# Maxima thirteen tiles ahead, one more convolution part on GpSimd, and a second image replicated from SBUF to SBUF

## Chip, cores and metric

The kernel runs on one NeuronCore of a Trainium2 chip. What counts is the device time of one execution in microseconds (us). Engines are called PE (TensorE), DVE (VectorE), ACT (ScalarE), POOL (GpSimd) and SP (SyncE, here only an issuer of DMAs).

## What is computed

Two images of 128 channels and 32x32 pixels (N = 1024 positions), float32, go through two residual blocks.

```python
# block 1: group norm, then attention in 8 heads of 16 channels
xh = gn(x).reshape(2, 8, 16, 1024)
q, k, v = (einsum('god,bgdn->bgon', W, xh) + bias for W, bias in ...)
attn = softmax(einsum('bgdi,bgdj->bgij', q, k) * 16 ** -0.5, axis=-1)
x = x + proj(einsum('bgij,bgdj->bgdi', attn, v), Wp, bp)
# block 2: group norm, depthwise 7x7 convolution, layer norm over channels, MLP
y = depthwise_conv_7x7(gn(x), conv_w, padding=3) + conv_b
y = (y - mean_c(y)) * rsqrt(var_c(y) + 1e-6) * ln_g + ln_b
x = x + (gelu(y @ w1 + b1) @ w2 + b2)           # 128 -> 512 -> 128
```

## The kernel before, in words

The order of instructions on each engine is written out by hand, and semaphores tie the engines together. Each engine takes its instructions strictly in that order.

**Attention.** The 2 x 8 heads are numbered t = 0 to 15, and each has 8 tiles of 128 positions, so that the tiles are n = 0 to 127. Softmax needs the maximum of every row of scores. For it PE computes the scores of tile k (`scores`, L886, two matmuls into one half `sm[k % 2]` of four PSUM banks), DVE takes the maximum (`maxima`, L668), POOL splits eight of them in two parts (`split_max`, L457 and L459), PE turns them (`turn_max`, L918), ACT copies them (L541) and SP sends them by a DMA as two more rows of the operand q (`row_max`). Then PE computes the same scores again, transposed and with the maximum taken off (`scores_t`, L933), ACT takes the exponential (L576), and PE multiplies by v two tiles at a time (`times_v`, L944, into one bank). The maxima run `AHEAD` tiles in front: the loop over heads, `head(t)` on each engine, does tile n of the second computation and tile n + AHEAD of the first, and the prologue does the first AHEAD tiles. The turns of a head (`turn_max` for the next one, `turn_u` for the sums of the last one, which DVE then divides in `normalise`) stand behind tile j = `TURN_AT` of the head.

**Block 2 of image 0** starts inside the loop, since heads 0 to 7 are image 0. The 49 taps of the depthwise convolution are split over three engines. PE does `PE_RUNS[0]` = 8 units of up to 8 taps in each half of the image (`conv`, L1033: a unit is four matmuls on the four 32-column strips of the array), which together are 28 taps. It reads `xr`, four copies of the padded image that are shifted by a column each and that DMAs lay down. DVE does 14 taps on the whole image (`conv_taps`, L711 and L715), and POOL does the other `POOL_TAPS` = 7 (L488, then L492 for the product and L495 for the sum). DVE adds POOL's sum and PE's (`conv_sum`, L724 and L728) to y, and only then can PE take the mean off (`centre_out`, L1057). The layer norm goes on through ACT's square (L600), `ln_var` (L1066), DVE's copy (L733), `ln_turn` (L1075), DVE, POOL's power (L499), DVE's `diag` (L744) and `ln_scale` (L1084). These steps of PE stand between the tiles of heads 14 and 15. The MLP (`mlp`, L1098, and `mlp_down`, L1112) and the projection of image 1 follow.

**Block 2 of image 1** comes last: the padded image `xpad` is written by DVE in two halves, SP sends each to DRAM (`send_pad`) and back in four shifted copies of a half into `xr` (`fill`), PE does 10 units a half, and DVE 14 taps on each half. `keep_busy` (L862) is a bfloat16 matmul whose result nobody reads.

## Time and profile before

| | us |
|---|---|
| median of 2 runs | 321.76 (319.73 and 323.79) |
| the profiled execution | 319.13 |
| its span, first to last instruction | 317.3 |

The span is what the trace covers, and 1.8 us of the profiled execution lie around it. Over the span PE is busy 93%, DVE 73%, ACT 55% and POOL 16%. A busy share counts matmuls at half clock as busy too.

### The profile page before, as it was taken

The numbers are of one execution on the slowest core, as the hardware profiler recorded it, in microseconds if no ns is written. First come the engines' busy times: TensorE is split into PE (matmuls) and PEld (weight loads), VectorE is DVE, ScalarE is ACT, GpSimd is POOL, SyncE is SP. The second block draws the span as 40 slices with busy tenths as digits, with TensorE's granted clock in tenths as the row PEclk, the third lists the DMA queues.
The fourth block names the chain that finished last, engine by engine and source line by source line (L and its number), as shares of the span: only waits on it lengthen the run. The fifth ranks groups of instructions, "written<-read, shape, count | busy, mean of one in ns | idle before, by whom it ended". The sixth has DMA issues, their size and how long they took to land.

```text
span 317.3 us, 5474 instructions
## 1 busy us (share of the span) xinstructions
PE 294.4 (93%) x2139; PEld 131.3 (41%) x2139; DVE 231.5 (73%) x267; ACT 173.0 (55%) x350; POOL 52.0 (16%) x67
## 2 busy tenths in 40 slices
PE   7999899999999999999997999999999899499995
PEld 3453544444444444444434444434334444123342
DVE  2847776988889889887888999957980359991131
ACT  1305255887878778787675877763347440001321
POOL 7000542000000000000000164856001000001010
PEclk9999756999999999999999999999999999899999
DMA  6274003113203312211302228610000007930000
GB/s 216 41 129 103 1 1 52 26 29 51 47 7 52 54 18 36 51 33 20 53 17 37 50 100 178 135 29 0 2 0 0 2 0 204 215 91 0 2 33 33
DMA packets 8393, 17.02 MB, mean 54 GB/s; under 512 B 2212, under 2 KB 3364, under 8 KB 8368
## 3 DMA queue, kind: packets, MB, share of 16 engines
q1 hardware_dynamic: 8176, 16.28, 23.8%
q10 hardware_dynamic: 192, 0.39, 0.8%
q8 instruction: 17, 0.28, 0.4%
q14 instruction: 8, 0.07, 0.1%
HBM read 7.76 MB, written 2.43 MB: 32 GB/s over the span
## 4 chain that ended last, share of the span: by engine, by line
PE 74%; DVE 11%; ACT 7%; DMA 3%; issue 2%; POOL 2%; SPq 0%; DVEq 0%; POOLq 0%
PE ps L933 18%; PE ps L944 18%; PE ps L1033 11%; DVE mx L668 7%; ACT pr L576 6%; PE ps L886 6%; PE ps L1098 4%; PE ps L862 3%; DMA xr<-pad_dram 3%; PE ps L836 3%; PE ps L1112 2%; PE ps L847 2%; PE ps L923 2%; PE ps L1084 1%; PE ps L1057 1%
## 5 line engine op out<-in xcount | busy, mean ns | idle before, releaser
L668 DVE TENSOR_REDUCE mx<-ps 128x1 f32<-128x1024 f32 x128 | 151.0, 1219 | 30.9 <-PE ps L886 30.7
L576 ACT ACTIVATE pr<-ps 128x512 f32<-128x512 f32 x256 | 133.3, 602 | 52.4 <-PE ps L933 52.1
L933 PE MATMUL ps<-qs,ks 50*128 50x512 f32 x256 | 96.5, 457 | 6.9 <-ACT pr L576 5.0
L886 PE MATMUL ps<-ks,qs 48*128 48x512 f32 x256 | 99.3, 466 | 2.2 <-DVE mx L668 2.1
L944 PE MATMUL ps<-pr,va 128*32 128x256 f32 x1024 | 70.2, 393 | 0.0
L933 PEld LDWEIGHTS ps<-qs,ks 50*128 50x128 f32 x256 | 43.6, 191 | 62.8 <-ACT pr L576 44.3
L886 PEld LDWEIGHTS ps<-ks,qs 48*128 48x128 f32 x256 | 43.6, 192 | 13.3 <-DVE mx L668 8.1
L944 PEld LDWEIGHTS ps<-pr,va 128*32 128x32 f32 x1024 | 27.1, 110 | 29.5 <-ACT pr L576 11.9
L715 DVE SCALAR_TENSOR_TENSOR hl<-xpad,w,hl 128x512 f32<-128x512 f32 (+1 forms) x39 | 38.2, 981 | 1.3
L1033 PE MATMUL ps<-xr,wt 128*32 128x512 f32 x288 | 35.0, 620 | 4.1 <-DMA xr<-pad_dram 4.1
L457 POOL CAST mparts<-mx 128x8 fp32r<-128x8 f32 x16 | 3.5, 218 | 154.2 <-DVE mx L668 154.2
L1033 PEld LDWEIGHTS ps<-xr,wt 128*32 128x32 f32 x288 | 8.9, 112 | 22.9 <-issue 17.6
L1098 PE MATMUL ps<-yc,w1g 128*128 128x512 f32 x32 | 16.3, 614 | 1.1 <-DVE yc L754 1.1
L600 ACT ACTIVATE xn<-ps 128x512 f32<-128x512 f32 (+1 forms) x3 | 2.2, 740 | 26.5 <-PE ps L1057 26.5
L862 PE MATMUL ps<-warm 128*128 128x512 bf16 x57 | 15.3, 420 | 1.4 <-POOL warm L440 1.4
L495 POOL TENSOR_TENSOR hl<-hl 128x1024 f32<-128x1024 f32 x6 | 15.3, 2555 | 0.5
L617 ACT ACTIVATE pr<-ps,b1s 128x512 f32<-128x512 f32 x8 | 5.5, 688 | 16.8 <-PE ps L1098 16.8
L499 POOL TENSOR_TENSOR rstd<-vareps,power 128x4 f32<-128x4 f32 (+1 forms) x3 | 3.7, 1232 | 65.3 <-DVE vareps L737 65.3
L531 ACT ACTIVATE va<-ps 128x128 f32<-128x128 f32 x16 | 2.9, 304 | 15.7 <-PE ps L847 15.7
L566 ACT ACTIVATE u<-ps 128x256 f32<-128x256 f32 x16 | 6.2, 384 | 9.1 <-PE ps L944 9.1
L733 DVE COPY variance<-ps 128x128 f32<-128x128 f32 (+1 forms) x3 | 1.0, 336 | 13.1 <-PE ps L1066 13.1
L862 PEld LDWEIGHTS ps<-warm 128*128 128x128 bf16 x57 | 5.9, 112 | 8.8 <-issue 3.4
(92 smaller groups left out, 199.0 us busy)
## 6 DMA issues: line engine op xcount, KB each, us to landing
qs<-hl SPq DMA_DIRECT2D x48, 64.0 KB, 2.4
ks<-hl SPq DMA_DIRECT2D x42, 64.0 KB, 2.4
xr<-pad_dram SPq DMA_DIRECT2D x8, 304.0 KB, 7.9
xr<-pad_dram SPq DMA_DIRECT2D x4, 380.0 KB, 6.4
xr<-pad_dram SPq DMA_DIRECT2D x4, 361.0 KB, 5.9
pad_dram<-xpad SPq DMA_DIRECT2D x2, 304.0 KB, 2.8
xs<-x SPq DMA_DIRECT2D x2, 256.0 KB, 2.9
xs<-x SPq DMA_DIRECT2D x1, 512.0 KB, 4.6
```

What stands on the lines that cost most here:

```text
L495: nc.gpsimd.tensor_tensor(acc_pool, acc_pool, product, ALU.add).then_inc(S("pool_tap"), 1)
L576: nc.scalar.activation(pr[:, n % PR, c * HALF:(c + 1) * HALF], bank("half", n, c), ACT.Exp, scale=SCALE).then_inc(exp_done, 1)
L668: nc.vector.tensor_reduce(mx[:, s % 2, i:i + 1], sm[(NT * s + i) % 2], AX.X, ALU.max).then_inc(max_done, 1)
L715: nc.vector.scalar_tensor_tensor(out=sums, in0=window(k, tap), scalar=weight(tap), in1=sums, op0=ALU.mult, op1=ALU.add).then_inc(S("dve_ta ...
L836: last = nc.tensor.matmul(projected[b][i][:, c * HALF:(c + 1) * HALF], vec(C_WQ + i * P, P), xn[:, b, c * HALF:(c + 1) * HALF], start=True ...
L847: last = nc.tensor.matmul(o, xn[:, b, j * P:(j + 1) * P], vec(C_WV, P), start=True, stop=True)
L862: nc.tensor.matmul(pv, warm[:, 0:P], warm[:, :], start=True, stop=True)
L886: last = nc.tensor.matmul(sm[k % 2][:, c * HALF:(c + 1) * HALF], qs[rows, cell_of(s) + i * P:cell_of(s) + (i + 1) * P], ks[rows, cell_of(s ...
L933: nc.tensor.matmul(bank("half", n, c), ks[rows, cell_of(t) + j * P:cell_of(t) + (j + 1) * P], qs[rows, cell_of(t) + c * HALF:cell_of(t) + ...
L944: last = nc.tensor.matmul(out_v[q * VW:(q + 1) * VW, :], va[:, n * VW:(n + 1) * VW], pr[:, n % PR, 2 * P * q:2 * P * (q + 1)], start=(j == ...
L1033: last = nc.tensor.matmul(conv_out[g * CG:(g + 1) * CG, half * HALF:(half + 1) * HALF], wt[:, g * KS * SPAN + m, :], rows[:, :, 0:SIDE], s ...
L1098: last = nc.tensor.matmul(sm[f % 2][:, cols], w1g[:, f * P:(f + 1) * P], yn[:, b, cols], start=True, stop=True)
```

## The change

- `AHEAD` goes from 15 to 13, so the prologue has 13 tiles of maxima, and the loop runs them until tile 2 of head 14. `TURN_AT` goes from 2 to 4. The prologue has three pairs of `keep_busy`.
- `PE_RUNS[0]` goes from 8 to 7. PE then does 25 taps, DVE 14 as before, and POOL 10 instead of 7. All 14 units of PE (two halves of 7) stand in head 14.
- In head 15 `centre_out` stands behind tile 1 (before: 3) and `ln_var` behind tile 3 (5), and `ln_turn` and `ln_scale` behind tiles 5 and 7 as before.
- DVE does all its taps before it waits for `first_bias`. Of the group norm of block 2 three steps come one or two tiles earlier.
- The padded image 1 goes straight from `xpad` to `xr` in 32 DMAs, half from SP's queue and half from ACT's. `keep_busy(10)` ahead of its convolution becomes `keep_busy(16)`.

```diff
--- before.py
+++ after.py
@@ -64,7 +64,7 @@
 FC = HID // P
 
 
-PE_RUNS = (8, 10)
+PE_RUNS = (7, 10)
 DVE_TAPS = (14, 14)
 PE_TAPS = tuple(n // SPAN * KS + n % SPAN * SHIFTS for n in PE_RUNS)
 PE_ROWS = tuple(-(-n // SPAN) for n in PE_RUNS)
@@ -86,11 +86,11 @@
 C_TAPS = C_MASK + CG
 C_CONV = C_TAPS + TAPS
 C_END = C_CONV + KS * KS
-AHEAD = 2 * NT - 1
+AHEAD = 2 * NT - 3
 LATER = 2
 UT_AT = 128
 GN_AT = 384
-TURN_AT = 2
+TURN_AT = 4
 BANKS = (4, 5, 7)
 FINISH = {(HEADS, 6): ("oc", 0), (HEADS + 1, 0): ("oc", 1), (HEADS + 1, 6): ("proj", 0), (HEADS + 2, 0): ("proj", 1),
           (HEADS + 2, 6): ("mean",), (HEADS + 3, 0): ("var",)}
@@ -347,6 +347,18 @@
                     queue.dma_start(
                         dst[rows_of(t) + g * D:rows_of(t) + (g + 1) * D, cell_of(t):cell_of(t) + N].bitcast(F32),
                         hl[h * D:(h + 1) * D, t // HEADS, i, n, :].bitcast(F32)).then_inc(S("stack", t), 16)
+
+        def ends(b, h):
+
+            return ((0, TOP[b] * WIDE), (TOP[b] * WIDE, (SIDE + PE_ROWS[b] - 1) * WIDE))[h]
+
+        def fill_directly(queue, h, shifts):
+
+            lo, hi = ends(1, h)
+            for s in shifts:
+                for g in range(GROUPS):
+                    queue.dma_start(xr[s * CG:(s + 1) * CG, g, lo:hi], xpad[g * CG:(g + 1) * CG, lo + s:hi + s])\
+                        .then_inc(S(f"rep{h}", 1), 16)
 
         @block.sync
         def _(sp):
...
@@ -404,9 +412,6 @@
 
                 lo, hi = ends(b, h)
                 sp.wait_ge(S(f"pad_sent{h}", b), 16)
-                if b and not h:
-                    sp.wait_ge(S("conv0", b - 1), 1)
-                    sp.wait_ge(S("conv1", b - 1), 1)
                 for s in range(SHIFTS):
                     sp.dma_start(xr[s * CG:(s + 1) * CG, :, lo:hi],
                                  pad_dram[b, :, lo + s:hi + s].rearrange("(g c) n -> c g n", c=CG))\
@@ -425,9 +430,8 @@
                 elif t == T - 2:
                     fill(0, 1)
             for h in range(2):
-                send_pad(1, h)
-            for h in range(2):
-                fill(1, h)
+                sp.wait_ge(S("xpad", 1), h + 1)
+                fill_directly(sp, h, (0, 1))
             for k, (b, lo, hi) in enumerate(OUTPUTS):
                 sp.wait_ge(S("fin"), k + 1)
                 sp.dma_start(out[b][:, lo:hi], fin[b][:, lo:hi]).then_inc(S("out"), 16)
@@ -605,7 +609,7 @@
                 nc.scalar.activation(yc[b][:, lo:hi], centred[:, lo:hi], ACT.Copy).then_inc(S("yc"), 1)
 
             also = {HEADS: {6: lambda: copy_oc(0)}, HEADS + 1: {0: lambda: copy_oc(1)},
-                    T - 1: {3: lambda: ln_square(0), 4: lambda: ln_centred(0)}}
+                    T - 1: {2: lambda: ln_square(0), 3: lambda: ln_centred(0)}}
             for t in range(T):
                 head(t, also.get(t, {}))
 
@@ -622,6 +626,9 @@
             a.wait_ge(S("ot_T", 1), 1)
             nc.scalar.activation(oc[:, 1, 0:HALF], lower[:, 0:HALF], ACT.Copy).then_inc(S("oc", 1), 1)
             gelus(0, 1)
+            for h in range(2):
+                a.wait_ge(S("xpad", 1), h + 1)
+                fill_directly(nc.scalar, h, (2, 3))
             ln_square(1)
             ln_centred(1)
             gelus(1, 0, 2)
@@ -768,22 +775,21 @@
 
             for k in range(AHEAD):
                 maxima(*divmod(k, NT))
-            also = {HEADS + 1: {6: lambda: residual(0)},
+            also = {HEADS + 1: {6: lambda: residual(0), 7: lambda: gn_half(v, B, 0, x1[:, 0, :], S("x1", 0), 1)},
                     HEADS + 2: {0: lambda: residual(1),
-                                3: lambda: gn_half(v, B, 0, x1[:, 0, :], S("x1", 0), 1),
-                                4: lambda: gn_half(v, B, 1, x1[:, 0, :], S("x1", 0), 2),
-                                5: lambda: gn_aggregate(v, B),
+                                2: lambda: gn_half(v, B, 1, x1[:, 0, :], S("x1", 0), 2),
+                                3: lambda: gn_aggregate(v, B),
                                 6: lambda: gn_spread(v, B)},
                     HEADS + 3: {0: lambda: gn_vareps(v, B), 2: lambda: apply_mid(0, 0), 3: lambda: apply_mid(0, 1)}}
             for t in range(T - 2):
                 head(t, also.get(t, {}))
-            maxima(T - 1, NT - 1)
-            conv_taps(0, 0, 2)
+            for k in range(NT * (T - 2) + AHEAD, NT * T):
+                maxima(*divmod(k, NT))
+            conv_taps(0, 0, 4)
+            normalise(T - 3)
+            conv_taps(0, 4)
             v.wait_ge(S("lnb"), 1)
             nc.vector.tensor_tensor(b1s[:, :], sm[1][:, 0:FC], vec(V_B1, FC), ALU.add).then_inc(S("b1"), 1)
-            conv_taps(0, 2, 6)
-            normalise(T - 3)
-            conv_taps(0, 6)
             conv_sum(0)
             normalise(T - 2)
             ln_copy(0)
@@ -1006,11 +1012,14 @@
                     project(1, 0, k - 3, k - 2)
                 if k in (6, 7):
                     project(1, 1, k - 6, k - 5)
+                if k == NT:
+                    t_.wait_ge(S("copied0"), 1)
+                if k in (NT, NT + 1, NT + 4):
+                    keep_busy(2)
                 if k == NT + 1:
-                    t_.wait_ge(S("copied0"), 1)
                     turn_max(0)
-                if k in (NT + 3, NT + 4):
-                    project_v(1, 4 * (k - NT - 3), 4 * (k - NT - 2))
+                if k in (NT + 2, NT + 3):
+                    project_v(1, 4 * (k - NT - 2), 4 * (k - NT - 1))
             t_.wait_ge(S("kones"), 32)
             t_.wait_ge(S("va", 1), 1)
 
@@ -1021,10 +1030,10 @@
 
 
                 if lo == 0:
-                    t_.wait_ge(S(f"rep{half}", b), 16 * SHIFTS)
+                    t_.wait_ge(S(f"rep{half}", b), 16 * SHIFTS * (GROUPS if b else 1))
                     if b == 0:
                         t_.wait_ge(S("wt"), 1)
-                        t_.wait_ge(max_done, NT * T)
+                        t_.wait_ge(max_done, NT * T - 1)
                 for m in range(lo, hi):
                     dy, e = m // SPAN, m % SPAN
                     at = (dy + half * SIDE // 2) * WIDE + e * SHIFTS
@@ -1116,9 +1125,8 @@
 
             units = PE_RUNS[0]
             quads = [(conv, 0, n // units, n % units, n % units + 1) for n in range(2 * units)]
-            head(T - 2, [(3, first_bias)] + [(2 + n // 2, *quads[n]) for n in range(12)])
-            head(T - 1, [((n - 12) // 2, *quads[n]) for n in range(12, 2 * units)]
-                 + [(3, centre_out, 0), (5, ln_var, 0), (5, ln_turn, 0), (7, ln_scale, 0)])
+            head(T - 2, [(5, first_bias)] + [(3 + n // 3, *quads[n]) for n in range(2 * units)])
+            head(T - 1, [(1, centre_out, 0), (3, ln_var, 0), (5, ln_turn, 0), (7, ln_scale, 0)])
             times_v(NT * T - 2)
             times_v(NT * T - 1)
             mlp(0, 0, 0)
@@ -1142,7 +1150,7 @@
             mlp(0, 3, 1)
             for f in range(FC):
                 mlp_down(0, f)
-            keep_busy(10)
+            keep_busy(16)
             units = PE_RUNS[1]
             conv(1, 0, 0, units)
             conv(1, 1, 0, 2)
```

DVE at the end of the maxima (L668 is a maximum, L711 and L715 are taps, L676 and L678 `normalise`, L783 the sum behind `first_bias`, L724 and L728 `conv_sum`). Before:

```order
L668 TENSOR_REDUCE mx<-ps 128x1 x6
L711 TENSOR_SCALAR hl<-xpad,w 128x1024
L715 SCALAR_TENSOR_TENSOR hl<-xpad,w,hl 128x1024
L783 TENSOR_TENSOR b1s<-ps,w 128x4
L715 SCALAR_TENSOR_TENSOR hl<-xpad,w,hl 128x1024 x4
L676 RECIPROCAL rden<-us 128x8
L678 TENSOR_TENSOR ot<-us,rden 128x8x16
L715 SCALAR_TENSOR_TENSOR hl<-xpad,w,hl 128x1024 x8
L724 TENSOR_TENSOR hl<-hl 128x1024
L728 TENSOR_TENSOR xn<-ps,hl 128x1024
```

After (the same operations are L675, L718, L722, L683, L685, L792, L731 and L735):

```order
L675 TENSOR_REDUCE mx<-ps 128x1 x6
L718 TENSOR_SCALAR hl<-xpad,w 128x1024
L722 SCALAR_TENSOR_TENSOR hl<-xpad,w,hl 128x1024 x3
L683 RECIPROCAL rden<-us 128x8
L685 TENSOR_TENSOR ot<-us,rden 128x8x16
L722 SCALAR_TENSOR_TENSOR hl<-xpad,w,hl 128x1024 x10
L792 TENSOR_TENSOR b1s<-ps,w 128x4
L731 TENSOR_TENSOR hl<-hl 128x1024
L735 TENSOR_TENSOR xn<-ps,hl 128x1024
```

The 14 taps now follow the last maximum with no wait for PE's `first_bias` between them. POOL behind the last maximum (the first two rows are `split_max(15)`). Before:

```order
L457 CAST mparts<-mx 128x8
L459 TENSOR_TENSOR mparts<-mx,mparts 128x8
L492 TENSOR_SCALAR hl<-xpad,w 128x1024
L495 TENSOR_TENSOR hl<-hl 128x1024
L492 TENSOR_SCALAR hl<-xpad,w 128x1024
L495 TENSOR_TENSOR hl<-hl 128x1024
L499 TENSOR_TENSOR rstd<-vareps,power 128x8
```

After:

```order
L461 CAST mparts<-mx 128x8
L463 TENSOR_TENSOR mparts<-mx,mparts 128x8
L496 TENSOR_SCALAR hl<-xpad,w 128x1024
L499 TENSOR_TENSOR hl<-hl 128x1024
L496 TENSOR_SCALAR hl<-xpad,w 128x1024
L499 TENSOR_TENSOR hl<-hl 128x1024
L496 TENSOR_SCALAR hl<-xpad,w 128x1024
L499 TENSOR_TENSOR hl<-hl 128x1024
L496 TENSOR_SCALAR hl<-xpad,w 128x1024
L499 TENSOR_TENSOR hl<-hl 128x1024
L496 TENSOR_SCALAR hl<-xpad,w 128x1024
L499 TENSOR_TENSOR hl<-hl 128x1024
```

Of POOL's taps two stood behind the last maximum, and now five do, since the first five keep their places. PE from `centre_out` (L1057, L1066 after) to `ln_turn` (L1075, L1084 after). Before:

```order
L1057 MATMUL ps<-xn,w 128x512 x2
L933 MATMUL ps<-qs,ks 128x512 x2
L944 MATMUL ps<-pr,va 32x256 x8
L933 MATMUL ps<-qs,ks 128x512 x2
L1066 MATMUL ps<-xn,w 32x256 x4
L1075 MATMUL ps<-w,variance 128x4 x2
```

After:

```order
L1066 MATMUL ps<-xn,w 128x512 x2
L939 MATMUL ps<-qs,ks 128x512 x2
L950 MATMUL ps<-pr,va 32x256 x8
L939 MATMUL ps<-qs,ks 128x512 x2
L1075 MATMUL ps<-xn,w 32x256 x4
L939 MATMUL ps<-qs,ks 128x512 x2
L929 MATMUL ps<-w,u 128x128 x2
L950 MATMUL ps<-pr,va 32x256 x8
L939 MATMUL ps<-qs,ks 128x512 x2
L1084 MATMUL ps<-w,variance 128x4 x2
```

Two tiles of scores, one product with v and one turn now stand between `ln_var` and `ln_turn`, where nothing stood before.

## Rows read from the trace of the kernel before

**Rows 1.** Chain that ended last, heads 14 and 15: start us, us, engine, line.

```profile
216.00 1.86 PE ps L1033 x16
217.85 0.66 PE ps L933 x2
218.51 1.00 PE ps L944 x16
...
238.21 1.91 PE ps L1057 x4
...
247.42 2.00 PE ps L1084 x4
```

**Rows 2.** Timeline of DVE behind the maxima: start us, us, operation, idle before.

```profile
209.12 0.80 DVE L711 TENSOR_SCALAR hl<-xpad,w 128x1024 f32<-128x1024 f32 x1
...
216.03 0.16 DVE L783 TENSOR_TENSOR b1s<-ps,w 128x4 f32<-128x4 f32 x1 [4.79 <-PE ps L1044]
217.42 3.29 DVE L715 SCALAR_TENSOR_TENSOR hl<-xpad,w,hl 128x1024 f32<-128x1024 f32 x1
...
223.72 10.52 DVE L715 SCALAR_TENSOR_TENSOR hl<-xpad,w,hl 128x1024 f32<-128x1024 f32 x8
...
235.69 1.23 DVE L728 TENSOR_TENSOR xn<-ps,hl 128x1024 f32<-128x1024 f32 x1 [0.19 <-PE ps L1033]
```

**Rows 3.** Timeline of POOL, its taps of image 0.

```profile
190.49 1.12 POOL L492 TENSOR_SCALAR hl<-xpad,w 128x1024 f32<-128x1024 f32 x1
191.69 2.37 POOL L495 TENSOR_TENSOR hl<-hl 128x1024 f32<-128x1024 f32 x1
...
216.22 3.42 POOL L495 TENSOR_TENSOR hl<-hl 128x1024 f32<-128x1024 f32 x1
```

**Rows 4.** Timelines of PE and of ACT at the end of the prologue.

```profile
32.88 0.73 PE L886 MATMUL ps<-ks,qs 48*128 48x512 f32 x2 [0.65 <-DVE mx L668]
...
34.67 1.16 PE L847 MATMUL ps<-w,xn 128*128 128x128 f32 x8
...
40.55 0.62 PE L933 MATMUL ps<-qs,ks 50*128 50x512 f32 x1
...
38.79 1.47 ACT L531 ACTIVATE va<-ps 128x128 f32<-128x128 f32 x8 [5.58 <-PE ps L847]
```

**Rows 5.** Chain that ended last, products with v in heads 0 and 1.

```profile
53.56 1.01 PE ps L944 x16
...
61.95 1.00 PE ps L944 x16
...
64.56 1.00 PE ps L944 x16
```

**Rows 6.** Stretches: us, busy of PE, PEld, DVE, ACT, POOL; clock, DMA share, GB/s.

```profile
30.00:38.00 8.00, 6.96 (x27) 3.99 (x27) 7.03 (x7) 2.26 (x3) 5.03 (x4) 0.88 0.02 3
38.00:54.00 16.00, 15.93 (x81) 8.03 (x84) 9.44 (x10) 8.78 (x23) 5.54 (x5) 0.53 0.15 25
```

**Rows 7.** PE alone in that view, convolution of image 1 (clock 1.00: 2.4 GHz).

```profile
274.00:276.00 2.00, 1.58 (x12) 0.75 1.04 207
...
278.00:280.00 2.00, 2.00 (x20) 0.90 0.92 280
```

**Rows 8.** Chain that ended last, image 1.

```profile
274.42 12.21 PE ps L1033 x96
286.63 1.05 PE ps L1057 x2
```

**Rows 9.** Timelines of SP, PE and DVE in the same stretch.

```profile
262.19 1.02 SPq L400 DMA_DIRECT2D pad_dram<-xpad  x2
264.57 3.65 SPq L411 DMA_DIRECT2D xr<-pad_dram  x8
...
268.04 2.32 PE L862 MATMUL ps<-warm 128*128 128x512 bf16 x10
...
285.33 0.68 DVE L728 TENSOR_TENSOR xn<-ps,hl 128x512 f32<-128x512 f32 x1
```

2 lines of the change are left out of this document (removed).

## Prediction, made before the changed kernel ran

> **What bounds the kernel now.** I read the chain of work that ended last first, then the timelines of the engines where the diff touches them, then PE's clock by stretches. Through the heads the chain alternates between PE, ACT's exponentials and DVE's maxima, and a pair of tiles takes 64.56 - 61.95 = 2.61 us [rows 5]. Four places matter for this diff.
>
> (a) At the end of the prologue PE stands at the lower of its two clock levels, 1.2 GHz, from about 37 us to about 53 us: the granted clock is 0.88 over 30 to 38 and 0.53 over 38 to 54 [rows 6].
>
> (b) DVE's last maximum ends at 209.12. After two taps DVE idles 4.79 us for `first_bias` (in 216.03), then goes on, and y of image 0 is ready at 235.69 + 1.23 = 236.92 [rows 2]. PE takes it up at 238.21, so PE's own queue, and not DVE or POOL, is what y waits for there, by 1.3 us. `ln_scale` ends at 247.42 + 2.00 = 249.42 [rows 1]. From there to the end of the span at 317.3 the chain is the same in both kernels up to image 1.
>
> (c) One add of POOL took 3.42 us where another took 2.37 [rows 3], and one tap of DVE took 3.29 us (217.42) where eight in a row took 10.52 / 8 = 1.31 each [rows 2]. They were in flight together: POOL's started at 216.22, during a DVE tap, and ended at 219.64; DVE's next tap ended 1.07 us after that. Neither worked while the other did, and they took turns.
>
> (d) For image 1 the convolution on PE waits for the DMAs until 274.42 [rows 8], 268.04 + 2.32 = 270.36 being the end of PE's other work [rows 9]. Yet its result is added by DVE at 285.33 with no idle time before it [rows 9], after taps that ran back to back, while PE gets to `centre_out` at 286.63 [rows 8]. DVE's taps are only 286.63 - 286.01 = 0.6 us behind PE as the bound.
>
> **The prologue, two tiles shorter: 2.2 us less.** Head 0 starts at 40.55, right behind ACT's copies of v, 38.79 + 1.47 = 40.26, which wait for `project_v`. Both batches of `project_v` move up by a tile, and the tiles 13 and 14 go. From tile 10 at 32.88 (33.2 with the two pairs of `keep_busy` in front, at 0.23 us a matmul [rows 9]) PE has two tiles of 0.66 and two batches of 1.16 less overlap 0.07 each [rows 4] to do: 33.2 + 1.32 + 2.18 = 36.7, and the copies land at 38.3. The last `keep_busy` pair fits beside them. So head 0 starts at 38.3, 2.2 us earlier.
>
> **The clock in the first heads: 0 to 3.7 us less, I take 1.9.** The first six tiles took 53.56 - 40.55 = 13.0 us, most of it at the lower level. At the pace of [rows 5] they take 3 x 2.61 = 7.8, with 0.9 for the first scores and 0.5 for the turn 9.3, which is 3.7 less. The `keep_busy` pairs close waits of PE such as the 0.65 us before 32.88 [rows 4]; but the first tiles of head 0 carry no product with v and are thin on PE, and in 38 to 54 PE was busy 15.93 of 16 us and the clock stayed low all the same [rows 6]. I take half, and keep both ends for the range.
>
> **Two tiles of maxima moved into head 14: 2.8 us more.** The last maximum then stands behind tile 114 and not 112. A tile takes 2.61 / 2 = 1.3 us [rows 5], and I take 1.4 for these later heads, where DVE has more to do: 2.8. The last maximum so ends at t0 = 209.12 - 2.2 - 1.9 + 2.8 = 207.8. The steps of the group norm that move by a tile or two cost the same DVE time at another place, and the maxima of head t + 1 are turned behind tile 4 of head t, as far behind their last tile as before, with three tiles or 3.9 us left for a copy and a DMA (a hop over DRAM is 264.57 - 262.19 = 2.4 us [rows 9]): both at nothing, +-0.7 in the range.
>
> **The taps behind it: DVE and POOL in turn, 34.7 us where 27.8 stood.** DVE's own work from t0: one tap of 0.84, 13 of 1.31, `normalise` 0.5, the bias 0.1, together 18.5 us. The 4.79 us of idling goes. But POOL now has five taps to do behind the last maximum, at the same time as DVE's 14, where before it had two, of which one and a half fell into DVE's idle time. By (c) each add of 2.38 us costs DVE 3.29 - 1.31 = 1.98 us, that is its duration less 0.4. Five adds cost 9.9. The product (1.12 us) was never seen against a tap. Its cost is between 0 and 1.12 less 0.4: I take 0.75 each, 3.7 together, since it reads the same tile as the add does in the same engine, and put 0 into the range. DVE is through at t0 + 32.2, POOL, which gets a turn after each of DVE's first ten or eleven instructions, before it. `conv_sum` needs 1.22 and 1.23 more, less what overlaps: y is ready at t0 + 34.7 = 242.5, against 236.92.
>
> The Trainium skill, SBUF — State Buffer, section Who interferes with whom, states that a DVE instruction with two SBUF inputs and a GpSimd instruction that reads SBUF lock each other out for the whole instruction. By that rule, the product blocks as well, and the sum is the one above; the trace agrees for the add only (3.42 us for 2.37).
>
> **PE behind y.** PE's 14 units are 14 x 0.93 = 13 us [rows 1] and with five tiles of 0.66, two products of 1.00, the bias 1.0 and two turns end near t0 + 19.7; then it does tiles 0 and 1 of head 15 and stands at `centre_out` from about t0 + 22 = 229.8 until 242.5. All of head 15 behind it stands too. From `centre_out`'s start to `ln_scale`'s end it was 249.42 - 238.21 = 11.2 us. Between `ln_var` and `ln_turn` there now are 0.66 + 0.44 + 1.00 + 0.66 = 2.8 us of PE, of which 0.5 was a wait for DVE before; ACT's square is late by 0.3: 13.8 us. The 13 us without work cost clock. After 4.1 us without work before 274.42 the clock was 0.75 over 274 to 276 and 0.90 over 278 to 280 [rows 7], so the upper level was back some 5 us after PE took up work. In the 5 us after 242.5 PE's part of the chain at full clock would be half done: +2.5. The other bound is (a), where the lower level lasted 16 us: then nearly all of PE's 8 us up to `ln_scale` doubles, +8. The work here is dense at first, so I take 2.5. `ln_scale` ends at 242.5 + 13.8 + 2.5 = 258.8, which is 9.4 us later than 249.42.
>
> **Image 1: DMA 2.4 us earlier, worth 0.6, and I take +1.1 net.** The hop over DRAM, 264.57 - 262.19 = 2.4 us, goes. The bytes into `xr` stay 3.0 and 2.4 KB a row; the rate in that time was 207 GB/s [rows 7]. An issue took 3.65 / 8 = 0.46 us on SP [rows 9]; eight on each of two queues for the first half are 3.7 us, less than the 274.42 - 264.57 = 9.9 us from the first issue to the convolution, so twice as many DMAs cost nothing if they get the old rate. The convolution then starts at 272.0 (on the old time scale); the six more `keep_busy` end at 271.7. Its 12 units at full clock take 10.3 us, and PE is at `centre_out` at 282.3. There it waits for DVE until 286.0. The gain is 0.6 us, and a new wait of 3.7 us is set before it. Behind the old wait of 4.1 us PE ran at the lower level for some 3.4 us (half of 274 to 276, the 2 us between the rows, a fifth of 278 to 280 [rows 7]); there it hit a convolution with time to spare, here it hits the chain, for 1.7 us. Net +1.1; the ends are -0.6 (clock stays) and +3 (the DMAs take until 276, since both queues read the same quarter of `xpad` at the same time).
>
> The Trainium skill, DMA: Bandwidth & Descriptors, section Issuing engines are not separate DMA queues, says that two issuing engines share the same 16 DMA engines and save only issue time. By that rule the second queue gives nothing here, as I have it.
>
> **Sum.** 319.13 + 9.4 + 1.1 = 329.6; I say 329.5. The profiled execution of before lies 2.6 us below the median of the two runs, 321.76. A measurement of this kernel can tell about 2% from no change, 6.4 us: 315.3 and 328.2 are the bounds.
>
> **Rivals.**
> *No turns between DVE and POOL*, the overlap in (c) being an accident of one pair. Then DVE is through 18.5 us after t0 and POOL 5 x 3.7 + 2 = 20.5 us after it, y is ready 2.5 us later at 230.8, 1 us after PE comes to it, and `ln_scale` ends at 230.8 + 13.8 = 244.6, 4.8 us earlier: 319.1 - 4.8 + 1.1 = 315.4, and 313.5 if the clock is kept in the first heads. That is faster than before. Against it speaks (c), where each engine is late by the other's time. It decides from the point where POOL and DVE are both through within PE's 22 us. Chance 0.15.
> *Only the adds block*: 3.7 us less, 325.8. Chance 0.15.
> *The clock stays low* at both places as in (a): +1.9 and +5.5, 336.9. Chance 0.1. *The DMAs of image 1 are slow*: +1.9, 331.4. Chance 0.1.
> *The likeliest, as summed*: 0.5, with its own range of 326.5 (clock kept in the first heads and in image 1) to 333.
>
> **From this:** faster by over 2% 0.12 (most of the first rival); within 2% 0.34 (its rest, most of the adds-only rival, and the lower end of my own case); slower 0.54. The range 320 to 337 leaves out the first rival and the upper end of the clock.
>
> **What would show it.** In the changed kernel's trace: products and adds of POOL of 2.4 and 3.5 us, and DVE taps that alternate between them, between the last maximum and y; PE idle for 10 us or more before the first layer norm matmul; the granted clock at 0.5 there; head 0 at 38.3; the convolution of image 1 starting some 2.4 us sooner behind the padding and PE waiting for DVE at its end. I am wrong if DVE's 14 taps take under 25 us, if POOL is through before DVE's fifth tap, or if y is ready before PE has finished its 14 units.

## The result and the profile after: slower, 334.8 us

| | before | changed |
|---|---|---|
| median, us | 323.86 (10 executions, 319.34 to 325.32) | 334.81 (11 executions, 329.13 to 338.79) |
| the profiled execution | 319.13 | 334.81 |
| its span | 317.3 | 333.0 |
| mean granted clock in it | 0.968 | 0.954 |

The executions of the changed kernel stand at three heights, 329.1 to 329.6 (four), 334.8 (two) and 337.5 to 338.8 (five), with clocks of 0.974, 0.954 and 0.933 to 0.939. Three more executions on record, not in the table, took 330.0, 336.9 and 340.5. The ratio to before, which counts only executions within 1.5% of a kernel's fastest (of the changed kernel the lowest group), is 1.023 (95% interval 1.016 to 1.031); by the medians it is 334.81 / 323.86 = 1.034. The forecast was 329.5 with a range of 320 to 337, and slower by over 2% was its likeliest case; the median lies in the range, five of the eleven executions lie above it, and the interval of the ratio reaches down to 1.6%, so that "over 2%" holds by the medians and is not certain by the ratio. The profiled execution is 5.3 us above the forecast, and that difference is taken apart below.

Before and after at the same points of the program, in us from the start of the span:

| | before | changed | later by |
|---|---|---|---|
| head 0 starts | 40.55 | 39.01 | -1.5 |
| last maximum ends, first tap starts (t0) | 209.12 | 213.97 | 4.9 |
| y of image 0 ready | 236.92 | 248.28 | 11.4 |
| `ln_scale` ends | 249.42 | 264.09 | 14.7 |
| DVE starts the padded image 1 | 261.32 | 276.00 | 14.7 |
| `centre_out` of image 1 | 286.63 | 300.76 | 14.1 |
| the span ends | 317.3 | 333.0 | 15.7 |

**DVE and POOL behind the maxima.** The timeline of DVE, answering to [rows 2]:

```profile
213.97 0.80 DVE L718 TENSOR_SCALAR hl<-xpad,w 128x1024 f32<-128x1024 f32 x1
...
221.72 24.05 DVE L722 SCALAR_TENSOR_TENSOR hl<-xpad,w,hl 128x1024 f32<-128x1024 f32 x10
...
247.06 1.22 DVE L735 TENSOR_TENSOR xn<-ps,hl 128x1024 f32<-128x1024 f32 x1
```

and of POOL, answering to [rows 3]:

```profile
216.14 2.18 POOL L496 TENSOR_SCALAR hl<-xpad,w 128x1024 f32<-128x1024 f32 x1
218.40 3.24 POOL L499 TENSOR_TENSOR hl<-hl 128x1024 f32<-128x1024 f32 x1
...
240.19 3.18 POOL L499 TENSOR_TENSOR hl<-hl 128x1024 f32<-128x1024 f32 x1
```

Ten taps took 24.05 us where eight took 10.52 [rows 2], so 2.4 us each and not 1.31, and all five of POOL's pairs look like the two shown: 2.0 to 2.2 us for a product of 1.12 and 3.2 for an add of 2.37. Four neighbouring pieces of the chain that ended last (start us, us) show the alternation:

```profile
223.03 1.99 DVE hl L722
225.05 3.30 DVE hl L722
228.37 2.04 DVE hl L722
230.43 3.31 DVE hl L722
```

A tap behind a product takes 2.0 us and one behind an add 3.3. So each POOL instruction costs DVE its own duration less 0.4 (2.0 - 1.3 = 0.7 for 1.12, 3.3 - 1.3 = 2.0 for 2.37), the product too.

**PE waits for y**, answering to [rows 1]: 

```profile
248.34 3.78 PE L1066 MATMUL ps<-xn,w 128*128 128x512 f32 x4 [13.22 <-DVE xn L735]
...
262.10 1.99 PE L1093 MATMUL ps<-diag,w 128*128 128x512 f32 x4 [0.93 <-DVE diag L751]
```

The first row is `centre_out` behind an idle PE of 13.22 us, at half clock (3.78 us, where `ln_scale`, the same number of matmuls, took 1.99). The stretches, answering to [rows 6] (PE busy; then PEld, DVE, ACT, POOL; then the clock):

```profile
38.00:54.00 16.00, 15.48 (x84) 7.17 (x85) 9.52 (x8) 8.37 (x21) 5.54 (x5) 0.60 0.15 26
...
230.00:250.00 20.00, 6.78 (x44) 2.56 (x41) 18.04 (x10) 3.65 (x7) 13.01 (x5) 0.73 0.00 0
250.00:262.00 12.00, 11.00 (x77) 4.52 (x75) 2.17 (x5) 8.08 (x14) 1.66 (x1) 0.88 0.00 0
```

The clock records put the half level (1.2 GHz) at 41.2 to 54.8, 239.1 to 252.8 and 300.6 to 304.0. The second stretch began 4 us into PE's wait and ended 4.5 us behind it; the first lay where PE was busy 15.48 of 16 us.

**Image 1**, timelines of DVE (the padding), SP, ACT and PE, answering to [rows 8] and [rows 9]:

```profile
276.00 1.52 DVE L322 TENSOR_SCALAR xpad<-xs,gn_mean,gn_rstd 128x544 f32<-128x544 f32 x2 [0.75 <-POOL gn_rstd L338]
276.87 10.79 SPq L360 DMA_DIRECT2D xr<-xpad  x16
276.88 10.48 ACTq L360 DMA_DIRECT2D xr<-xpad  x16
282.72 3.62 PE L868 MATMUL ps<-warm 128*128 128x512 bf16 x16
286.27 10.51 PE L1042 MATMUL ps<-xr,wt 128*32 128x512 f32 x96
...
300.76 2.07 PE L1066 MATMUL ps<-xn,w 128*128 128x512 f32 x2 [3.98 <-DVE xn L735]
```

The convolution starts 10.3 us behind the padding, where it was 13.1 before (261.32 to 274.42), and no DMA is waited for: the 16 `keep_busy` run until then (282.72 + 3.62 = 286.34). What comes in its place is PE's wait of 3.98 us for DVE, and `centre_out` at half clock behind it.

### The profile page after: what moved, and what is told of

The parts are those of the page before. It is cut to its first block, busy times and chain, and to the rows that moved or that the text cites. A ratio compares the mean times of both kernels' runs of the same rounds, so it can differ in the third digit from the quotient of the medians.

```text
span 333.0 us, 5492 instructions
## 1 busy us (share of the span) xinstructions
PE 300.6 (90%) x2135; PEld 136.6 (41%) x2135; DVE 243.2 (73%) x267; ACT 172.8 (52%) x350; POOL 70.3 (21%) x73
## 4 chain that ended last, share of the span: by engine, by line
PE 64%; DVE 25%; ACT 6%; issue 3%; POOL 1%; DVEq 0%; POOLq 0%
PE ps L939 17%; PE ps L950 16%; DVE hl L722 14%; PE ps L892 6%; DVE mx L675 6%; ACT pr L580 6%; PE ps L1107 4%; PE ps L868 4%; PE ps L842 2%; PE ps L1042 2%; PE ps L1121 2%; PE ps L1066 2%; DVE ot L685 2%; PE ps L929 1%; PE ps L853 1%
## 5 line engine op out<-in xcount | busy, mean ns | idle before, releaser
L675 DVE TENSOR_REDUCE mx<-ps 128x1 f32<-128x1024 f32 x128 | 151.3, 1219 | 33.8 <-PE ps L892 33.4
L939 PE MATMUL ps<-qs,ks 50*128 50x512 f32 x256 | 98.6, 455 | 6.0 <-ACT pr L580 3.5
L950 PE MATMUL ps<-pr,va 128*32 128x256 f32 x1024 | 71.1, 397 | 0.0
L939 PEld LDWEIGHTS ps<-qs,ks 50*128 50x128 f32 x256 | 44.4, 191 | 59.7 <-ACT pr L580 38.3
L722 DVE SCALAR_TENSOR_TENSOR hl<-xpad,w,hl 128x512 f32<-128x512 f32 (+1 forms) x39 | 47.8, 1225 | 1.3
L950 PEld LDWEIGHTS ps<-pr,va 128*32 128x32 f32 x1024 | 27.3, 111 | 30.9 <-ACT pr L580 12.1
L1042 PE MATMUL ps<-xr,wt 128*32 128x512 f32 x272 | 31.6, 603 | 0.0
L499 POOL TENSOR_TENSOR hl<-hl 128x1024 f32<-128x1024 f32 x9 | 25.6, 2842 | 0.8
L1066 PE MATMUL ps<-xn,w 128*128 128x512 f32 x8 | 6.9, 984 | 17.2 <-DVE xn L735 17.2
L868 PE MATMUL ps<-warm 128*128 128x512 bf16 x69 | 19.2, 425 | 1.4 <-POOL warm L444 1.4
L496 POOL TENSOR_SCALAR hl<-xpad,w 128x1024 f32<-128x1024 f32 x9 | 14.9, 1655 | 0.6
L868 PEld LDWEIGHTS ps<-warm 128*128 128x128 bf16 x69 | 7.0, 111 | 10.6 <-issue 4.5
## 6 DMA issues: line engine op xcount, KB each, us to landing
xr<-pad_dram SPq DMA_DIRECT2D x4, 304.0 KB, 5.3
```

Of the source, the lines that this page charges most:

```text
L496: nc.gpsimd.tensor_scalar(image(product), window(0, tap), weight(tap), 0.0, ALU.mult, ALU.add)\
L499: nc.gpsimd.tensor_tensor(acc_pool, acc_pool, product, ALU.add).then_inc(S("pool_tap"), 1)
L675: nc.vector.tensor_reduce(mx[:, s % 2, i:i + 1], sm[(NT * s + i) % 2], AX.X, ALU.max).then_inc(max_done, 1)
L722: nc.vector.scalar_tensor_tensor(out=sums, in0=window(k, tap), scalar=weight(tap), in1=sums, op0=ALU.mult, op1=ALU.add).then_inc(S("dve_ta ...
L868: nc.tensor.matmul(pv, warm[:, 0:P], warm[:, :], start=True, stop=True)
L939: nc.tensor.matmul(bank("half", n, c), ks[rows, cell_of(t) + j * P:cell_of(t) + (j + 1) * P], qs[rows, cell_of(t) + c * HALF:cell_of(t) + ...
```

## The experiments

Every experiment was timed beside new executions of before on its chip: medians 320.08 (7 executions) for the runs with the taps on POOL and the busy wait, 320.40 (13) for the next four, 320.15 (23) for the last four. Ratios are to these, counted as above. Beside the changed kernel the median of before was 323.86, some 3.7 us higher, so that its ratios of 1.023 and 1.034 can't be compared with those below; to a before of 320.08 its median would be 1.046. The place in question is read in each profile as a distance from t0, because what lies ahead of t0 differs from one execution to the next, as the table in the middle of this section shows.

The theory: DVE and POOL take turns, and y is late by POOL's part behind the last maximum. Its rivals: y is late because the last maximum is late or PE's clock is low, and POOL's taps are only beside it.

**Three of POOL's taps left out** (of the changed kernel's ten, the last three).

```diff
-POOL_TAPS = KS * KS - PE_TAPS[0] - DVE_TAPS[0]
+POOL_TAPS = KS * KS - PE_TAPS[0] - DVE_TAPS[0] - 3
```

> The changed kernel with the last three of POOL's ten taps left out (so y of image 0 lacks 3 of its 49 taps). In the changed kernel DVE's 14 taps and one normalise take 31.7 us (213.97 to 245.69), and PE waits 13.2 us for y. Theory A, DVE and POOL take turns: only two POOL taps are left behind the last maximum, each costing DVE about 2.0 (add) and 0.7 us (product), so DVE takes 18.5 + 5.4 = 24 us, the wait of PE falls to 5 to 6 us and the time falls by 7 to 10 us. Theory B, DVE's taps are slow for another reason (14 in a row beside PE's dense convolution and the DMAs of head 15): DVE still takes about 31 us and the time stays within 2 us.

Measured: 326.1 (four executions, 322.6 to 333.7), ratio 1.012 (1.002 to 1.021). DVE's 14 taps and `normalise` took 23.5 us from t0 instead of 31.7, and y was ready at t0 + 26.1 instead of 34.3, 8.2 us less for three products and three adds. By the 0.7 and 2.0 above they would be 8.1.

**All ten taps kept, three of them moved into POOL's idle time.** Nothing is left out here; two, three and three taps stand ahead of POOL's last three splits of the maxima, and two behind the last.

```diff
-            conv_taps(0, 1)
+            conv_taps(0, 2)
             split_max(T - 3)
-            conv_taps(1, 3)
+            conv_taps(2, 5)
             split_max(T - 2)
-            conv_taps(3, 5)
+            conv_taps(5, 8)
             split_max(T - 1)
-            conv_taps(5, POOL_TAPS)
+            conv_taps(8, POOL_TAPS)
```

> The changed kernel with all ten POOL taps, but three of them moved into POOL's idle times of 3.5 to 4.4 us ahead of its splits for heads 13, 14 and 15 (groups of 2, 3, 3 and 2 taps instead of 1, 2, 2 and 5). There DVE takes maxima from PSUM. Theory A: two taps are left behind the last maximum, DVE takes 24 us for its taps, and the time falls by 7 to 10 us, as with the taps left out; the maxima (1.2 us each) do not get slower beside POOL's taps. Rival C, the splits come late (a tap takes 3.7 us, the gaps are 3.5 to 4.4) and PE's turn waits for them: up to 0.3 us each, 1 us in all. Rival B, it is the number of POOL's taps at any place that counts: no gain.

Measured: 331.1 (329.4 to 331.3), ratio 1.037 (1.030 to 1.043). Timelines of DVE and PE, and the stretch behind y:

```profile
219.32 15.83 DVE L722 SCALAR_TENSOR_TENSOR hl<-xpad,w,hl 128x1024 f32<-128x1024 f32 x10
```

```profile
237.73 3.78 PE L1066 MATMUL ps<-xn,w 128*128 128x512 f32 x4 [5.05 <-DVE xn L735]
...
256.50 3.78 PE L1093 MATMUL ps<-diag,w 128*128 128x512 f32 x4
```

```profile
236.00:260.00 24.00, 22.27 (x82) 8.55 (x82) 3.86 (x7) 8.35 (x14) 1.66 (x1) 0.51 0.00 0
```

The ten taps are back at 15.83 us and y at t0 + 26.1: the part on turns is confirmed with POOL's whole work in place. The three taps cost nothing at their new place, although DVE isn't idle there. It takes maxima from PSUM, and both engines keep their pace side by side (timelines of DVE and POOL):

```profile
203.73 4.63 DVE L675 TENSOR_REDUCE mx<-ps 128x1 f32<-128x1024 f32 x4
```

```profile
203.76 1.16 POOL L496 TENSOR_SCALAR hl<-xpad,w 128x1024 f32<-128x1024 f32 x1
205.00 2.39 POOL L499 TENSOR_TENSOR hl<-hl 128x1024 f32<-128x1024 f32 x1
```

Of the 128 maxima the 17 that lie almost wholly beside POOL's taps took 1.22 us on average, and so did those without POOL. The turns are thus shown for taps, which read two tiles of SBUF, and for `normalise`, whose product took 2.25 us beside POOL in place of the 0.29 us without it, and not for every instruction of DVE.

But 6.8 of the 8.2 us were lost again. The clock fell 1.5 us ahead of `centre_out`, after PE's wait of only 5.05 us, and stayed at half for 23.9 us although PE was busy 22.27 of 24. From `centre_out` to the end of `ln_scale` it took 256.50 + 3.78 - 237.73 = 22.55 us, against 15.75 in the changed kernel. With three taps left out it was the same (a wait of 5.04 us, then 22.55 us, half level for 27.3 us). A shorter wait came with a longer stretch at half clock. By the medians 3.7 us are left of the 8.2, and none of the four executions (329.4 to 331.3, each with a clock of 0.947) lies below the changed kernel's lowest group.

**PE takes its eighth unit back**, so that POOL has seven taps, two of them behind the last maximum.

```diff
-PE_RUNS = (7, 10)
+PE_RUNS = (8, 10)
...
-            head(T - 2, [(5, first_bias)] + [(3 + n // 3, *quads[n]) for n in range(2 * units)])
+            head(T - 2, [(5, first_bias)] + [(3 + min(n // 3, 4), *quads[n]) for n in range(2 * units)])
```

> The changed kernel with PE_RUNS back at 8, so PE does 16 units (all in head 14, four in its last tile) and POOL 7 taps, two of them behind the last maximum. Theory A: as with three taps left out, minus up to 1.7 us for two more units of PE if PE is then what y waits for: DVE 24 us from its first tap, PE's wait 4 us, the time 6 to 9 us less. Theory B: DVE still about 31 us, no gain.

Measured: 329.96 (321.9 to 333.8), ratio 1.016 (1.002 to 1.029). Four executions at 321.9, 326.3 and twice 333.7 don't give a useful median; the profiled one is the 326.3. DVE's part was 23.5 us again. PE waited 3.34 us, the clock fell at the end of the wait and for 3.4 us only, and `centre_out` to `ln_scale` took 15.3 us.

**PE kept busy in its wait**, all of the changed kernel's work in place.

```diff
+            def fill_wait(n):
+                for _ in range(n):
+                    nc.tensor.matmul(sm[1][:, HALF:N], warm[:, 0:P], warm[:, :], start=True, stop=True)
...
-            head(T - 1, [(1, centre_out, 0), (3, ln_var, 0), (5, ln_turn, 0), (7, ln_scale, 0)])
+            head(T - 1, [(1, fill_wait, 54), (1, centre_out, 0), (3, ln_var, 0), (5, ln_turn, 0), (7, ln_scale, 0)])
```

> The changed kernel with 54 bfloat16 matmuls (0.216 us each, 11.7 us) that nobody reads in PE's wait of 13.2 us for y of image 0. In the changed kernel the granted clock is 0.73 over 230 to 250 and 0.88 over 250 to 262, and the first matmuls behind the wait take twice their time (3.78 us instead of 1.91). Theory: that clock costs 2.5 to 3.5 us of the chain; with PE kept busy the granted clock is 1.0 there, the four matmuls take 1.9 us and the time falls by 2.5 to 3.5 us. Rival: the clock falls all the same or the chain behind y is bound by DVE, POOL and ACT, and under 1 us is gained.

Measured: 330.55 (329.7 to 331.4), ratio 1.036 (1.029 to 1.043). PE's timeline:

```profile
233.40 11.83 PE L873 MATMUL ps<-warm 128*128 128x512 bf16 x54
...
246.70 1.98 PE L1071 MATMUL ps<-xn,w 128*128 128x512 f32 x4 [1.48 <-DVE xn L735]
...
258.37 1.98 PE L1098 MATMUL ps<-diag,w 128*128 128x512 f32 x4 [0.93 <-DVE diag L751]
```

`centre_out` takes 1.98 us instead of 3.78, and from its start to the end of `ln_scale` it is 13.65 us, 2.1 less than in the changed kernel. y is at t0 + 34.3 as before: work in the wait doesn't shorten it. None of its four executions lies above 331.4, so nothing like the groups at 334.8 and 338 was seen, but none lies below the changed kernel's lowest group either. That group, 5.4 us below the profiled execution, is not explained by the clock behind y, which is worth 2.1 us; a prologue without its stretch at half clock, worth up to 5.1 us (below), would fit, but no execution of that group was profiled.

**The DMAs of image 1 back over DRAM**, in the changed kernel.

```diff
             for h in range(2):
-                sp.wait_ge(S("xpad", 1), h + 1)
-                fill_directly(sp, h, (0, 1))
+                send_pad(1, h)
+            for h in range(2):
+                fill(1, h)
...
-            for h in range(2):
-                a.wait_ge(S("xpad", 1), h + 1)
-                fill_directly(nc.scalar, h, (2, 3))
...
-                    t_.wait_ge(S(f"rep{half}", b), 16 * SHIFTS * (GROUPS if b else 1))
+                    t_.wait_ge(S(f"rep{half}", b), 16 * SHIFTS)
```

> The changed kernel with image 1 replicated over DRAM on SP's queue again, the rest as changed (16 bfloat16 matmuls ahead of the convolution too). In the changed kernel the convolution of image 1 starts 10.3 us behind the first padding instruction (276.00 to 286.27) and PE then waits 3.98 us for DVE's taps; before it started 13.1 us behind it and did not wait. Theory, DVE's taps are the bound either way: the convolution starts 2.5 to 3 us later, PE's wait for DVE falls from 4.0 to about 1 us, centre_out of the second piece moves by under 0.7 us and the time stays within 1 us. Rival, the hop matters: the time grows by 2.4 us or more.

Measured: 335.16 (328.5 to 339.0), without a ratio, since no other execution is within 1.5% of the fastest. In the profile the convolution starts 13.0 us behind the padding, PE reaches `centre_out` without a wait, and from the padding to the end of the span it is 55.84 us, 1.2 less than the 57.0 of the changed kernel.

**The direct DMAs alone**, in the kernel before (its `keep_busy(10)` kept).

```diff
...
             for h in range(2):
-                send_pad(1, h)
-            for h in range(2):
-                fill(1, h)
+                sp.wait_ge(S("xpad", 1), h + 1)
+                fill_directly(sp, h, (0, 1))
...
+            for h in range(2):
+                a.wait_ge(S("xpad", 1), h + 1)
+                fill_directly(nc.scalar, h, (2, 3))
...
-                    t_.wait_ge(S(f"rep{half}", b), 16 * SHIFTS)
+                    t_.wait_ge(S(f"rep{half}", b), 16 * SHIFTS * (GROUPS if b else 1))
```

> The kernel before with only the replication of image 1 changed (32 DMAs from SBUF to SBUF on SP's and ACT's queues, keep_busy(10) as before). Theory: the convolution starts 2.5 to 3 us earlier, then PE stands for some 4 us in front of centre_out of the second piece, whose start moves by 0 to 0.7 us; behind that wait the granted clock may fall and take 1 to 2 us. The time from the padding (261.32) to the end of the span, 56.0 us, becomes 55.4 to 57. Rival, the hop matters: 53.5 or less.

Measured: 324.79 (321.6 to 327.9), ratio 1.013 (1.002 to 1.023). PE's timeline at the end of the first convolution part, and its first matmuls:

```profile
275.58 10.51 PE L1047 MATMUL ps<-xr,wt 128*32 128x512 f32 x96 [0.15 <-DMA xr<-xpad]
291.15 1.77 PE L1071 MATMUL ps<-xn,w 128*128 128x512 f32 x2 [5.06 <-DVE xn L742]
```

The convolution starts 9.2 us behind the padding (13.1 before), and all but 0.5 us of it (`centre_out` is 24.8 us behind the padding, before 25.3) turns into a wait of 5.06 us for DVE with the half level behind it. Padding to end is 57.09 us against 56.0: +1.1, from this side too. The rest of the 1.013 is not the DMAs': this profile's padding starts at 266.39, 5.1 us later than before's, and the edit changes nothing ahead of it.

**`TURN_AT` = 4 alone**, in the kernel before.

```diff
-TURN_AT = 2
+TURN_AT = 4
```

> The kernel before with only TURN_AT = 4 instead of 2. In the changed kernel two heads in the first half take 22.66 us, before 22.21 (splits of maxima at 59.60 to 139.23 for 7 heads against 57.78 to 135.43), which over the loop is most of the 3 us by which its last maximum is later than I forecast. Theory T, the turn at tile 4 costs that (its place among the three rotating banks beside ACT's other copies): the same 0.45 us per two heads appears here, the last maximum ends 2 to 3 us later than at 209.12 and the time grows by 2 to 3 us. Rival A, AHEAD = 13 costs it: two heads stay at 22.2 us and the time stays within 1 us.

Measured: 320.25 (ten executions, 318.3 to 325.4), ratio 1.000 (0.995 to 1.004). Two heads take 22.2 us, as before. No cost of the turns' place is seen.

**Early taps and an earlier layer norm in the kernel before**: seven units on PE, 16 taps on DVE, eight on POOL, placed early as above.

```diff
-PE_RUNS = (8, 10)
-DVE_TAPS = (14, 14)
+PE_RUNS = (7, 10)
+DVE_TAPS = (16, 14)
...
-                 + [(3, centre_out, 0), (5, ln_var, 0), (5, ln_turn, 0), (7, ln_scale, 0)])
+                 + [(1, centre_out, 0), (3, ln_var, 0), (3, ln_turn, 0), (5, ln_scale, 0)])
```

> Built on the kernel before (AHEAD 15, TURN_AT 2, image 1 over DRAM) to use what the first runs showed: POOL does 8 taps, all ahead of the last maximum in its idle times (groups of 2, 3 and 3), DVE 16 taps with no wait for the bias among them, PE 14 units, centre_out behind tile 1 of head 15, ln_var and ln_turn behind tile 3 and ln_scale behind tile 5. If it is the turns with POOL that cost DVE, its 16 taps and normalise take 0.84 + 15 x 1.31 + 0.5 = 21 us, y is ready 23.6 us behind the last maximum, some 4 us earlier than before, centre_out starts at 233.7 to 235 instead of 238.21, the second piece of work follows 3 to 4 us earlier and the time is 315 to 317 us on the scale on which before is 319.1. If DVE's taps are slow for another reason, it is slower than before.

Measured: 325.21 (323.3 to 330.7), ratio 1.015 (1.006 to 1.024): slower than before. On DVE's timeline:

```profile
218.08 15.80 DVE L715 SCALAR_TENSOR_TENSOR hl<-xpad,w,hl 128x1024 f32<-128x1024 f32 x12
...
238.68 1.22 DVE L728 TENSOR_TENSOR xn<-ps,hl 128x1024 f32<-128x1024 f32 x1 [3.54 <-PE ps L1032]
```

Twelve taps at 1.32 us each with POOL nearly out of the way, and then `conv_sum` waits 3.54 us for PE's convolution. PE is the bound again: its last two units stand behind tile 0 of head 15 there. So y is ready at t0 + 28.2 where it was at t0 + 27.8, and not the 4 us earlier that were expected, and `centre_out` to `ln_scale` takes 13.3 us where it took 11.2. Speeding up DVE and POOL beyond PE gave nothing.

### Where the late last maximum comes from

The seven profiles that share the changed kernel's program up to t0, all but the place of a few taps and units, and the half level of the clock at the prologue's end in each:

| kernel | half clock in the prologue, us | t0 |
|---|---|---|
| three taps left out | 0 | 208.86 |
| taps early | 6.8 | 211.54 |
| busy wait | 6.8 | 212.31 |
| eight units | 10.2 | 212.72 |
| the changed kernel mended (the last version below) | 10.2 | 212.82 |
| the changed kernel | 13.7 | 213.97 |
| over DRAM | 13.7 | 214.33 |

So the stretch has no fixed length in one program, and it is worth up to 5.1 us. But even without any, t0 is 208.86, no earlier than before's 209.12 with its 17.1 us at half clock. Something in the heads is slower. POOL's splits of the maxima come once a head. Before (start us, us; the bracket is POOL's idle time):

```profile
91.02 0.19 POOL L457 CAST mparts<-mx 128x8 fp32r<-128x8 f32 x1 [10.53 <-DVE mx L668]
102.21 0.19 POOL L457 CAST mparts<-mx 128x8 fp32r<-128x8 f32 x1 [10.72 <-DVE mx L668]
113.23 0.19 POOL L457 CAST mparts<-mx 128x8 fp32r<-128x8 f32 x1 [10.55 <-DVE mx L668]
```

After:

```profile
93.91 0.19 POOL L461 CAST mparts<-mx 128x8 fp32r<-128x8 f32 x1 [11.18 <-DVE mx L675]
104.92 0.19 POOL L461 CAST mparts<-mx 128x8 fp32r<-128x8 f32 x1 [10.54 <-DVE mx L675]
116.55 0.19 POOL L461 CAST mparts<-mx 128x8 fp32r<-128x8 f32 x1 [11.16 <-DVE mx L675]
```

Two heads took 22.21 us and now take 22.64, with every second head at 11.6 instead of 11.2. PE's timeline between two products with v tells why. Before, in most tiles each transposed score (L933) starts together with one for the maxima (L886):

```profile
97.92 1.07 PE L944 MATMUL ps<-pr,va 128*32 128x256 f32 x16
98.92 0.49 PE L933 MATMUL ps<-qs,ks 50*128 50x512 f32 x1
98.92 0.49 PE L886 MATMUL ps<-ks,qs 48*128 48x512 f32 x1
...
100.53 1.07 PE L944 MATMUL ps<-pr,va 128*32 128x256 f32 x16
```

After, in tiles 1 and 2 of every second head, one behind the other:

```profile
89.18 1.07 PE L950 MATMUL ps<-pr,va 128*32 128x256 f32 x16
90.18 0.50 PE L939 MATMUL ps<-qs,ks 50*128 50x512 f32 x1
90.52 0.39 PE L892 MATMUL ps<-ks,qs 48*128 48x512 f32 x1
90.75 0.39 PE L939 MATMUL ps<-qs,ks 50*128 50x512 f32 x1
...
92.24 1.07 PE L950 MATMUL ps<-pr,va 128*32 128x256 f32 x16
```

The pair takes 3.06 us instead of 2.61. The operands of head t lie in rows `t // 2 % 2 * 64` of the array, so heads 2m and 2m + 1 share rows and the next two use the others. Tile n + 13 belongs to head t + 1 for the first three tiles of head t, and where t is even, both matmuls want the same rows. With 15 ahead this is so for one tile, with 16 for none. The Trainium skill, TensorE: Matmul & The Clock Gate, section The mechanism, has a rule next to this: weight loads overlap with running matmuls "only when row_grp differs", that is, on other rows of the array. The rows above fit it, with 0.23 us from start to start on the same rows and 0.00 on different ones, but they show starts of matmuls; that it is the weight loads that don't overlap here isn't shown.

**`AHEAD` = 13 alone**, in the kernel before, with `TURN_AT` = 4 that it needs.

```diff
-AHEAD = 2 * NT - 1
+AHEAD = 2 * NT - 3
...
-TURN_AT = 2
+TURN_AT = 4
...
-            maxima(T - 1, NT - 1)
+            for k in range(NT * (T - 2) + AHEAD, NT * T):
+                maxima(*divmod(k, NT))
```

> The kernel before with AHEAD = 13 and TURN_AT = 4 (its maxima up to tile 2 of head 14), nothing else. TURN_AT = 4 alone left two heads at 22.2 us. In the changed kernel the two matmuls of a tile start together in most tiles (70.58 and 70.59), but one after the other, 0.23 us apart, in the first three tiles of every even head, where the tile of the maxima belongs to the next head, whose operands lie in the same rows of the array; before that is so in one tile only. Theory R (rows): two tiles more with 0.23 us each in every other head, two heads take 22.66 us here too, and the last maximum ends 2.8 (two tiles later) + 2 to 3 us - 1.5 us (shorter prologue) later. Rival: the changed kernel's slower heads come from its prologue or its other moves, and two heads take 22.2 us here.

Measured: 332.07 (four executions, 323.0 to 335.5), without a ratio for the same reason. POOL's timeline:

```profile
93.36 0.19 POOL L457 CAST mparts<-mx 128x8 fp32r<-128x8 f32 x1 [11.19 <-DVE mx L668]
104.37 0.19 POOL L457 CAST mparts<-mx 128x8 fp32r<-128x8 f32 x1 [10.54 <-DVE mx L668]
116.03 0.19 POOL L457 CAST mparts<-mx 128x8 fp32r<-128x8 f32 x1 [11.19 <-DVE mx L668]
```

22.67 us for two heads, from this one number. The last maximum ends at 214.75 with 10.2 us of half clock in the prologue. `AHEAD` alone, without one tap on POOL moved, makes t0 5.6 us later than before's. And the profiled execution is the lowest of the four: the others took 328.8, 335.3 and 335.5 at clocks of 0.947 and 0.923. So times nearly as high as the changed kernel's upper groups occur without its five POOL taps behind the last maximum, and with `AHEAD` = 13 alone the median is 12 us above that of before (320.15). Where the clock stood at half in them isn't known, since none was profiled.

### Versions that the experiments point to

**Image 1 rebalanced**, in the kernel before: direct DMAs, `keep_busy(16)`, and one more unit on PE for four fewer taps on DVE (a unit is up to four taps, not up to eight as the description of the kernel says: 8 units are 28 taps, 10 are 35 and 11 are 39).

```diff
-PE_RUNS = (8, 10)
-DVE_TAPS = (14, 14)
+PE_RUNS = (8, 11)
+DVE_TAPS = (14, 10)
...
```

> The kernel before with image 1 as in the change (SBUF to SBUF on two queues, 16 keep_busy) and, beside it, work moved from DVE to PE there: PE_RUNS[1] = 11 (39 taps) and 10 taps of DVE instead of 14. In the change PE stood 4.0 us for DVE, and the transfer that came earlier was worth nothing. If DVE's 28 tap instructions (0.785 us each) ahead of conv_sum are what bounded it, eight fewer of them let centre_out of the second piece start when PE is through: convolution from 9.5 to 10.3 us behind the padding, 13 units of 0.86 us, so 21 us behind the padding's start instead of 25.2 (before) and 24.8 (changed), no wait and no fall of the clock behind it, one unit more afterwards. The time from the padding to the end falls from 56.0 to about 53 us. Rival: the units of PE are the bound after all, 55.5 us or more.

Measured: 317.32 (twelve executions, 312.6 to 322.7), ratio 0.987 (0.982 to 0.992): faster than before by 1.3%, clear of noise. DVE, and PE:

```profile
281.48 0.69 DVE L742 TENSOR_TENSOR xn<-ps,hl 128x512 f32<-128x512 f32 x1 [2.80 <-PE ps L1047]
```

```profile
282.96 1.12 PE L1071 MATMUL ps<-xn,w 128*128 128x512 f32 x2
```

Now DVE waits 2.80 us for PE instead of PE for DVE, `centre_out` runs at full clock 21.6 us behind the padding (25.3 before), and padding to end is 53.12 us, 2.9 less. The start of `centre_out` moves with that of the convolution now, so the DMA path pays as soon as DVE is no longer late. That is argued from this profile: no run has the new split with the DMAs over DRAM, and how much of the 2.9 us is the DMAs' and how much the split's isn't shown.

**The same with `AHEAD` = 16**, so that no tile meets its own rows.

```diff
-AHEAD = 2 * NT - 1
+AHEAD = 2 * NT
...
```

> The same as e10_image_one with AHEAD = 16 instead of 15, so that no tile of the loop has both its matmuls on the same rows of the array. Theory R: two heads take 22.0 us instead of 22.2, the prologue is one tile longer and the end one tile earlier, and the time falls by 1 to 1.5 us against e10_image_one, which may be lost in the spread of the clock. Rival: the heads do not change, and the time stays.

Measured: 317.04 (six executions, 314.4 to 319.8), ratio 0.990 (0.984 to 0.995). Two heads take 21.97 us, 0.24 less than with 15, as the rows of the array have it. The prologue has a tile more, and a difference to the version above isn't shown.

**The changed kernel mended**: early taps on POOL, 18 matmuls in PE's wait, image 1 rebalanced as above.

```diff
-PE_RUNS = (7, 10)
-DVE_TAPS = (14, 14)
+PE_RUNS = (7, 11)
+DVE_TAPS = (14, 10)
...
-            head(T - 1, [(1, centre_out, 0), (3, ln_var, 0), (5, ln_turn, 0), (7, ln_scale, 0)])
+            head(T - 1, [(1, fill_wait, 18), (1, centre_out, 0), (3, ln_var, 0), (5, ln_turn, 0), (7, ln_scale, 0)])
```

> The changed kernel with the three mends together: POOL's taps in groups of 2, 3, 3 and 2 (DVE's taps 23.5 us instead of 31.7), 18 bfloat16 matmuls in PE's remaining wait of 5 us for y, and image 1 balanced (PE_RUNS[1] = 11, DVE 10 taps). By the ledger the y of image 0 comes 8.2 us earlier, the step from centre_out to the end of ln_scale takes 13.7 us instead of 15.8 (or 22.5 in the run with early taps alone, whose clock stayed low), and image 1 saves about 3 us: 13 us less than the changed kernel's profiled 334.8, and about as fast as the kernel before. What is left against the balanced kernel e10_image_one is the longer way from centre_out to ln_scale (+2.5) and the slower even heads (+3).

Measured: 316.21 (ten executions, 315.5 to 319.7), ratio 0.993 (0.988 to 0.998), with clocks of 0.983 to 1.0. PE's timeline:

```profile
238.99 1.98 PE L1071 MATMUL ps<-xn,w 128*128 128x512 f32 x4 [1.04 <-DVE xn L735]
```

`centre_out` to `ln_scale` is 13.65 us again, now with y at t0 + 26.1, and padding to end 53.1. The repairs hold together. The median is 18.6 us below the changed kernel's, of which 3.7 us are the difference between the two medians of before. It is the lowest median of the study, but its slower heads (22.6 us for two) stay, its lowest execution (315.5) isn't below that of the rebalanced kernel before (312.6), and that kernel's ratio (0.987) is the lower one too: that the mended kernel is the faster of the two isn't shown.

## Why the prediction was right, and what it sized wrong

**The turns of DVE and POOL: right.** 34.7 us from t0 to y were forecast and 34.3 measured; an add costs 2.0 (1.98) and a product 0.7 (0.75 taken, between 0 and 0.72). The two experiments that take POOL's instructions out of that stretch, by leaving work out and by moving it, both give 8.2 us back. The rival without turns (y 1 us after PE comes to it) and the one in which only the adds block are out.

**PE behind y: right.** A wait of 13 us was forecast, 13.22 measured; 13.8 us from `centre_out` to `ln_scale` without the clock, 13.65 with PE kept busy; the clock 2.5, measured 2.1. The upper bound of 8 was even passed: after waits of only 5 us the clock cost 22.55 - 13.65 = 8.9 us. I had carried the 5 us to the upper level's return over from one wait of 4.1 us in the trace of before, and the runs show no fixed return: 3.4 us behind a wait of 3.3, over 22 behind waits of 5.0, 4.5 behind one of 13.2.

**Image 1: right.** +1.1 was forecast. From the padding to the end of the span it is 57.0 against 56.0, by the direct DMAs alone in the kernel before 57.1, and going back over DRAM takes 1.2 off. The convolution started 2.8 us sooner (2.4 forecast), and the wait behind it is 3.98 us (3.7).

**The prologue: right in size.** Head 0 starts at 39.01. In this trace the first projection starts 0.5 us later than before's (9.37 against 8.87), so that is 38.5 where 38.3 was forecast.

**The clock in the first heads: wrong.** I took -1.9 us. The last product of head 0 starts at 55.3 against 56.1, so the prologue and the clock together gave 1.3 us (0.8 and the 0.5), where the prologue alone had given 2.0: the term measured +0.7. In it are some 0.45 us (an estimate, 3.06 - 2.61 above) for head 0's own two tiles on the same rows, which aren't the clock's. The other profiles of the same program put that product up to 5.1 us earlier. So the term can come out anywhere between +0.7 and some 4.4 us less, my range of 3.7 us was too narrow at both ends, and one profile can't tell which value an execution gets.

**Two tiles of maxima, 2.8 us: mis-sized.** From there to t0 there is 5.65 us more, 2.85 over my term. I priced two tiles at a tile's pace and took the pace of the heads as given. The pace changed: 0.45 us for two heads over 14 heads is 3.1. This could be read from the trace of before, where paired matmuls start together, and from `rows_of`; I never asked which tile of the other head a tile is paired with.

The sum: 0.5 for the start, 0.2 for the prologue, 2.6 for the clock, 2.85 for the heads, together 6.2 us later at t0; -0.4 for the taps, -0.5 behind y and -0.1 for image 1 (68.9 us from `ln_scale` to the end, where 67.9 + 1.1 was forecast). That makes 5.2, the difference between 329.5 and 334.8 but for rounding. Neither rival on the turns has a part in it. That the median stayed inside 320 to 337 is partly luck: both mis-sized terms lay outside their own ranges (0 to 3.7 us less, and 2.8 with 0.7 either way), and what left room for them was the rival in which the clock stays low behind y, which did not come about in this execution. Nor is the rival in which the clock stays low (336.9, chance 0.1) out for the five executions at 337.5 to 338.8: their clocks of 0.933 to 0.939 are lower than the 0.954 of the profiled one, and none of them was profiled. What is not settled: why the stretch at half clock is 3 us long behind one wait and 24 behind another.

## What to carry to other kernels

Before work is given to POOL, look at what DVE does at that time: beside DVE's taps, which read two tiles of SBUF, each POOL instruction costs DVE nearly its own duration, while beside a DVE that waits, or that takes maxima from PSUM, POOL's taps cost nothing here. When a distance between two interleaved streams is changed, look at which rows of the array meet, since a lost overlap of 0.23 us a tile, in two tiles of every other head, costs as much over the loop (2.85 us) as the two tiles that were moved (2.8). A transfer that is made faster pays only if its consumer's other input is not the next one late; here one unit more on PE and four taps fewer on DVE turned +1.1 us into -2.9.

## What the runs showed of the hardware that was not expected

- In one program the half level of PE's clock at the end of the prologue lasted 0, 6.8, 10.2 or 13.7 us, with PE busy 15.48 of 16 us in the profile of the changed kernel. It also fell near 167 to 171 us, with no wait of PE over 1.3 us in the 10 us ahead, in the profiles of the direct DMAs alone, of `TURN_AT` = 4, of the early layer norm and of `AHEAD` = 16. The kernel before spreads from 316.4 to 328.5 us, with clocks from 0.982 down to 0.93.
- After a wait of 13.2 us the upper level was back 4.5 us behind its end; after two waits of 5.0 us it took 22.4 and 23.2 us, in the first case with PE busy 22.27 of 24 us.
- 54 bfloat16 matmuls in the wait, with nobody reading them, kept the upper level there, and its four executions took 329.7 to 331.4, where eleven of the changed kernel took 329.1 to 338.8.
- DVE's maxima, read from PSUM, took 1.22 us beside POOL's taps and without them, and POOL's product and add took 1.16 and 2.39 us there; beside DVE's taps from SBUF they took 2.0 to 2.2 and 3.2.
- 32 DMAs on two queues, each with 16 issues in 10.5 to 10.8 us in the changed kernel, had the first half of the image landed within 9.2 us of the padding when they stood alone in the kernel before. Over DRAM with 8 issues it was 13.1.
